# First attention: ScalarE takes the exponentials from the score bank, head by head

### What is the reference?

```python
def _L0_xattn_ref(q, k, v, mask, wq, wk, wv, wo, bo):      # q = layernorm(x), k = v = ctx_1024
    qh = (q @ wq).reshape(N, Lq, 16, 16)
    kh = (k @ wk).reshape(N, Lk, 16, 16)
    vh = (v @ wv).reshape(N, Lk, 16, 16)
    scores = jnp.einsum('nqha,nkha->nhqk', qh, kh)
    scores = jnp.where(mask == 0, jnp.float32(-10000000000.0), scores)
    attn = jax.nn.softmax(scores / math.sqrt(16), axis=-1)
    out = jnp.einsum('nhqk,nkha->nqha', attn, vh).reshape(N, Lq, 256)
    return out @ wo + bo

x = x + jnp.tanh(g_xattn[0]) * _L0_xattn_ref(_layernorm(x), ctx_1024, ctx_1024, mask, wq, wk, wv, wo, bo)
...   # seven more blocks
```

### What was edited?

VectorE only reduces each score bank to the negated maxima of its four heads. ScalarE takes the exponentials straight from the bank, in four instructions of 128 x 128, each with its head's negated maximum as the bias column. The scale of 1/4 moves into the copy of q (the two parity columns are multiplied by it once, at the start). A score bank is now handed back to TensorE by the last exponential and not by the subtraction; the maxima have four places rather than two; the tile `shifted` is gone.

```diff
--- before.py
+++ after.py
@@ -292,6 +292,7 @@
     NF = 3
     with ExitStack() as ctx:
         sb = core.sbuf_in(ctx)
+        by_bias = (0, 1, 2, 3)
         w = {n: sb(f"{tag}_{n}", [P, KT, D]) for n in ("wq", "wk", "wv", "wo")}
         bo = sb(f"{tag}_bo", [P, D])
         gated_bias = sb(f"{tag}_gated_bias", [P, D])
@@ -307,8 +308,7 @@
         qT = [sb(f"{tag}_qT{j}", [P, 2, KT, P]) for j in range(2)]
         kT = [sb(f"{tag}_kT{j}", [P, KT, P]) for j in range(2)]
         v32 = [sb(f"{tag}_v{j}", [P, KT * 4, 2, 32]) for j in range(2)]
-        top = sb(f"{tag}_top", [P, 2, 4])
-        shifted = [sb(f"{tag}_shifted{j}", [P, 4, P]) for j in range(2)]
+        top = sb(f"{tag}_top", [P, 4, 4])
         probs = [sb(f"{tag}_probs{j}", [P, 4, P]) for j in range(2)]
         probsT = [sb(f"{tag}_probsT{j}", [P, 4, 4, P]) for j in range(2)]
         inv_sum = sb(f"{tag}_inv_sum", [P, D])
@@ -317,7 +317,7 @@
         score_bank, front_bank, pT_bank, out_bank = bank[0:4], bank[4], bank[5:7], bank[7]
         s = core.sems_in(tag, NORM_SEMS + [
             "w_q", "w_k", "w_v", "w_o", "diag", "cleared", "parity", "ctx_in0", "ctx_in1", "mask_in0", "mask_in1",
-            "mask_add", "xn", "filled", "evicted", "scores", "maxed", "shifted", "exped", "pT", "pT_out", "pv",
+            "mask_add", "xn", "filled", "evicted", "scores", "maxed", "exped", "pT", "pT_out", "pv",
             "inv", "headsT", "projected", "updated", "passed", "gated_bias", "x_biased"])
 
         block = ctx.enter_context(nc.Block())
@@ -409,7 +409,7 @@
                 pe.wait_ge(s["mask_add"], b + 1)
                 for i in range(4):
 
-                    after(pe, s["shifted"], b * 4 + (i - 3))
+                    after(pe, s["exped"], b * 4 + (i - 3))
                     nc.tensor.matmul(score_bank[i][:, :].rearrange("p (h k) -> p h k", h=4), mask_diag[:, :],
                                      mask_add[j][:, None, :].to_broadcast([P, 4, P]), start=True, stop=False)
                 for t in range(KT):
@@ -515,10 +515,12 @@
 
             def exp(b, i):
 
-                act.wait_ge(s["shifted"], b * 4 + (i + 1))
+                act.wait_ge(s["maxed"], b * 4 + (i + 1))
                 after(act, s["pT"], b * 4 + (i - 1))
-                nc.scalar.activation(probs[i % 2][:, :, :], shifted[i % 2][:, :, :], ACT.Exp, scale=scale
-                                     ).then_inc(s["exped"], 1)
+                for h in range(4):
+                    t = nc.scalar.activation(probs[i % 2][:, h, :], score_bank[i][:, h * P:(h + 1) * P], ACT.Exp,
+                                             bias=top[:, i, h:h + 1])
+                t.then_inc(s["exped"], 1)
 
             def take_pT(j, b, i):
 
@@ -546,7 +548,7 @@
             finish_norm_scalar(core, act, s, temps)
             take(0, 0, T)
 
-            act.wait_ge(s["parity"], 1)
+            act.wait_ge(s["parity"], 2)
             take(0, 0, QK)
 
             act.wait_ge(s["cleared"], 2)
@@ -573,13 +575,8 @@
                 src = score_bank[i][:, :].rearrange("p (h k) -> p h k", h=4)
 
                 dve.wait_ge(s["scores"], b * 4 + (i + 1))
-                nc.vector.tensor_reduce(top[:, i % 2, :], src, AX.X, ALU.max).then_inc(s["maxed"], 1)
-
-                dve.wait_ge(s["maxed"], b * 4 + (i + 1))
-                after(dve, s["exped"], b * 4 + (i - 1))
-                nc.vector.tensor_tensor(shifted[i % 2][:, :, :], src,
-                                        top[:, i % 2, :][:, :, None].to_broadcast([P, 4, P]), ALU.subtract
-                                        ).then_inc(s["shifted"], 1)
+                after(dve, s["exped"], b * 4 + (i - 3))
+                nc.vector.tensor_reduce(top[:, i, :], src, AX.X, ALU.max, negate=True).then_inc(s["maxed"], 1)
 
             def take_heads(j, b):
 
@@ -617,6 +614,9 @@
 
             nc.vector.tensor_reduce(parity[:, :], core.ident[:, :].rearrange("p (i o c) -> p o i c", o=2, c=HD),
                                     AX.XY, ALU.add).then_inc(s["parity"], 1)
+
+            dve.wait_ge(s["parity"], 1)
+            nc.vector.tensor_scalar(parity[:, :], parity[:, :], scale, None, ALU.mult).then_inc(s["parity"], 1)
             finish_norm_vector(core, dve, s, temps)
             norm(0, 0)
             norm(1, 1)
```

### Where does the old version spend its time?

The page is one execution under the profiler, slowest core; times in us unless marked ns, Lnnn a source line. Parts: engine busy times, 40 slices in busy tenths (PEclk is TensorE's granted clock), DMA queues, the critical chain, the costliest instruction groups (busy, mean ns, idle before and its releaser), DMA issues. The chain is left out here.

```text
span 1750.6 us, 32018 instructions
## 1 busy us (share of the span) xinstructions
PE 1363.0 (78%) x10573; PEld 1142.5 (65%) x10583; DVE 945.1 (54%) x2320; ACT 677.0 (39%) x1346; POOL 359.0 (21%) x448
## 2 busy tenths in 40 slices
PE   4999747788699957999999989999898975000475
PEld 3777625578699945888888877788888974000243
DVE  3777654666422244555555548322222552889796
ACT  3555444330344412333333343345544335410375
POOL 1000000012122211222222222456556420000100
PEclk9999966888699977999999978899999989555698
DMA  3000020483111125111111020122222424201001
GB/s 98 15 18 18 1 88 1 156 285 66 49 37 36 31 69 184 46 46 45 45 45 46 0 85 1 49 81 81 78 75 80 135 103 130 34 10 52 0 1 49
DMA packets 96675, 108.07 MB, mean 62 GB/s; under 512 B 27808, under 2 KB 83872, under 8 KB 96288
## 3 DMA queue, kind: packets, MB, share of 16 engines
q1 hardware_dynamic: 83136, 77.63, 14.8%
q0 software_dynamic: 9792, 26.75, 5.0%
q10 hardware_dynamic: 3664, 2.63, 0.5%
HBM read 85.28 MB, written 20.71 MB: 61 GB/s over the span
## 5 line engine op out<-in xcount | busy, mean ns | idle before, releaser
L3523 PEld LDWEIGHTS L2f_bank<-L2f_xT,L2f_w_tile 128*128 128x128 f32 x1264 | 157.8, 196 | 20.1 <-issue 9.5
L3523 PE MATMUL L2f_bank<-L2f_xT,L2f_w_tile 128*128 128x128 f32 x1264 | 161.5, 281 | 11.3 <-ACT L2f_xT L3583 5.5
L769 POOL TENSOR_TENSOR L2x_probs<-L2x_probs,L2x_inv_sum 128x512 f32<-128x512 f32 x64 | 65.2, 1039 | 290.6 <-DVE L2x_inv_sum L1037 290.6
L3633 DVE TENSOR_TENSOR L2f_hT<-L2f_gate_h,L2f_bank 128x256 f32<-128x256 f32 x79 | 33.3, 421 | 162.5 <-ACT L2f_gate_h L3590 116.2
L3448 POOL DMA_INDIRECT L2f_y_rows<-L2f_xn,L2f_put_row x79 | 78.0, 987 | 87.3 <-DVE L2f_xn L3649 73.0
L3540 PE MATMUL L2f_bank<-L2f_w_down,L2f_hT 128*128 x316 | 82.7, 384 | 11.7 <-DVE L2f_hT L3633 9.6
L3577 ACT COPY L2f_w_tile<-L2f_w_up 128x1024 f32 x79 | 82.8, 1048 | 20.6 <-issue 19.7
L3523 PEld LDWEIGHTS L1f_bank<-L1f_xT,L1f_w_tile 128*128 128x128 f32 x736 | 88.0, 196 | 1.1
L3523 PE MATMUL L1f_bank<-L1f_xT,L1f_w_tile 128*128 128x128 f32 x736 | 88.1, 279 | 0.0
L1019 DVE TENSOR_REDUCE L2x_top<-L2x_bank 128x4 f32<-128x512 f32 x64 | 43.9, 686 | 79.5 <-PE L2x_bank L838 79.5
L3440 POOL DMA_INDIRECT L2f_rows<-L2f_x_rows,L2f_take_row x79 | 76.8, 972 | 44.7 <-DVE L2f_take_row L3423 21.3
(11 more groups left out here) (658 smaller groups left out, 3237.1 us busy)
## 6 DMA issues: line engine op xcount, KB each, us to landing
L1f_w_up<-in_L_ffn_w SPq DMA_DIRECT2D x16, 512.0 KB, 8.5
L1f_w_down<-in_L_ffn_w SPq DMA_DIRECT2D x16, 512.0 KB, 8.9
L2f_got<-L2f_y_rows SPq DMA_DIRECT2D x16, 512.0 KB, 4.3
L2f_w_up<-in_L_ffn_gate_w SPq DMA_DIRECT2D x16, 256.0 KB, 2.8
L2f_w_up<-in_L_ffn_up_w SPq DMA_DIRECT2D x16, 256.0 KB, 3.0
L2f_w_down<-in_L_ffn_down_w SPq DMA_DIRECT2D x16, 256.0 KB, 3.5
x<-in_x SPq DMA_DIRECT2D x4, 512.0 KB, 7.3
L0x_ctx<-in_ctx SPq DMA_DIRECT2D x16, 128.0 KB, 2.1
```

What stands on the lines that cost most here:

```text
L769: nc.gpsimd.tensor_tensor(probs[c][:, :, :], probs[c][:, :, :], inv_sum[:, c, :][:, :, None].to_broadcast([P, 4, P]), ALU.mult).then_inc(s ...
L3523: x = nc.tensor.matmul(products(j, m), w_tile[j][:, at:at + P], xT[j][:, k * P:(k + 1) * P], start=(k == 0), stop=(k == KT - 1))
L3633: nc.vector.tensor_tensor(hT[j][:, 0:F], gate_h[j][:, 0:F], bank[2 + j][:, F:2 * F], ALU.mult).then_inc(q["h"], 1)
```

### How fast was the old version?

| | us |
|---|---|
| median of 3 runs | 1751.02 (1749.89 to 1751.3) |
| the profiled execution's own time | 1752.36 |
| its span | 1750.6 |
| TensorE busy (PE) | 1363.0 (78%) |
| VectorE busy (DVE) | 945.1 (54%) |
| ScalarE busy (ACT) | 677.0 (39%) |

### What did the forecast say?

TensorE was taken to bound the first attention; 1.0 us for each of 16 batches, a little less in the first and last, adds 15.5 us to the kernel before, giving 1766.5 us, with a range of 1757 to 1775.

### Did it help?

| | before | after |
|---|---|---|
| median | 1749.25 us (10 runs, 1744.3 to 1752.83) | 1762.24 us (10 runs, 1758.75 to 1767.92) |
| the profiled execution's own time | 1752.36 us | 1763.74 us |
| its span | 1750.6 us | 1762.0 us |

What follows compares the result with a forecast made beforehand.

Steps and rivals of the forecast that it cites:

- TensorE bounds the stage, and VectorE's subtraction was not on its path: First attention: TensorE busy 131.88 of 143 us; ScalarE waited 2.98 us for the 0.69 us subtraction, TensorE did not.
- Four exponentials of 128x128 cost 1.14 us: ScalarE, per group of four heads: four with a bias column take 1.14 us, 0.5 us more than the single exponential.
- 1.0 us per batch, in two halves: The third exponential delays the copy of v by 0.5 us, the fourth delays the last transposes by another 0.5 us.
- The first two exponentials have slack: Per batch, the first no longer waits for the subtraction; the second nearly ends before the first transposes' result is copied.
- 16 batches at 1.0 us, a little less at the ends, so 15.5 us: First attention: 1.0 us lost in each of 16 batches, a little less in the first and last, 15.5 us in all.
- The way to the other side: TensorE's 0.8 us of waits per batch are VectorE's, and go with the subtraction: about 1740 us; faster by over 0.2%: 0.07.

### Why was the prediction right, and which term was mis-sized?

**The main cause.** The kernel got slower (1749.25 to 1762.24 us, ratio 1.0079, interval 1.0062 to 1.0095) because the exponentials of a batch's third and fourth score bank take 0.52 us longer each (four instructions of 128x128 with a bias column where one of 128x512 stood), at a place where TensorE waits for ScalarE. With four instructions for the third and fourth bank alone, and one for each of the others, the kernel took 1759.59 us and a batch 12.29 us, the same 12.29 as with the whole change; with four for the first and second bank alone it took 1742.82 us and a batch 11.37 us. Each of the two waits grew by what the exponentials ahead of it grew: with one exponential per bank read from the bank (about 0.06 us longer) by 0.06 us, with four from the bank without a bias (0.17) by 0.16 to 0.17, with four from SBUF without a bias (0.28) by 0.27 to 0.28, with the whole change (0.52) by 0.52. Most of the 0.52 us is the bias column: from the bank, four took 0.79 to 0.81 us without it and 1.14 to 1.17 with it.

**TensorE bounds the stage, and VectorE's subtraction was not on its path.** It held for the steady batches. ScalarE waited 2.98 us for the subtraction ahead of a batch's first exponential, but TensorE had other products to make meanwhile. With the subtraction gone and a single exponential per bank, TensorE's waits in a batch stayed at 0.47 and 0.45 us (0.41 and 0.39 before), and the period at 11.38 us (11.26 before). ScalarE's long wait looked like a gain and was slack. In the last batch it did not hold: there VectorE's subtractions were on the path.

**Four exponentials of 128x128 cost 1.14 us.** It held. The prediction priced them by the second layer's activations: the same shape, from PSUM, with a bias column (26.2 us for 92). Measured: 1.14 to 1.17 us. This is why the sum came near: the row chosen had every operand of the new instruction. Where the same price was laid on exponentials without a bias, it was wrong: with the exponential only split in four, from SBUF and with the subtraction kept, four took 0.91 us and the kernel 1754.60 us, where about 1777 was expected.

On the price of such an instruction the Trainium skill, "ScalarE: Activation LUTs", section "What ACT_TABLE_LOAD costs", says that each operand that is a pointer to a 128x1 column adds about 93 ns, and that instructions back to back overlap by about 93 ns. On the first the runs agree: 87 and 89 ns. On the second they show more: four of 296 ns in 0.79 us from the bank overlap by (4 x 0.296 - 0.79) / 3 = 0.13 us, four of 307 ns in 0.91 us from SBUF by 0.11 us; there the measurements decide.

**1.0 us per batch, in two halves.** It held: TensorE's wait ahead of the transposes of x grew from 0.41 to 0.93 us, its wait ahead of the last four transposes from 0.39 to 0.91, and the period of a batch from 11.26 to 12.29 us.

**The first two exponentials have slack.** It held: after the second bank's exponentials, ScalarE still waited 0.32 us for the first group's transposes. The slack was small. With the subtraction kept and the exponential split in four with a bias column, four took 1.28 us and used it up: the period rose to 12.96 us, the time to 1773.66.

**16 batches at 1.0 us, a little less at the ends, so 15.5 us.** This term was mis-sized: the stage from the first mask products to the last update of x took 13.4 us more (186.62 and 199.99 us). The times of whole executions could not show that by themselves, as 13.0 us lie between the medians and the ratio gives 13.8 with an interval from 10.8 to 16.6. The last batch did not lose, it gained 1.6 us (from its mask products to its update 18.11 us before, 16.49 after), since there no next batch covers the chain of maximum, subtraction, exponential and transposes: with three subtractions fewer ahead of it, VectorE's fourth maximum starts 6.21 us after the mask products and not 8.25. The batch before it, which has no more transposes of x, lost 0.3 us only (10.87 to 11.18 us); the wait ahead of its last transposes is 0.85 us in both. The sum should have been 1.03 us for some 14 batches, less 1.3 us for these two: 13.1 us. The forecast of 1766.5 us lies 4.3 us above the median of 1762.24; 1.8 us of this come from its starting point, 1751.02 us from three executions where ten gave 1749.25. Of the other 2.5 us the traces put 2.1 on this term (15.5 against 13.4), which is less than the interval of the ratio.

**The way to the other side**, that the waits were VectorE's handed on through ScalarE, with about 1740 us, did not come true: with one exponential per bank and no subtraction the kernel took 1744.19 us, 0.15% faster than before (interval 0.04 to 0.26%). The waits were there still (0.47 and 0.45 us), and the steady batches gained nothing; the last batch did (15.53 us against 18.11).

### What carries over to other kernels?

Before moving work from an idle-looking engine to another, find the places where the bounding engine waits for the receiver, and price what is added ahead of each; here 0.5 us was free twice per batch and paid in full twice. Splitting one activation into several for the sake of a bias column is paid twice, once in instruction count (from SBUF 0.64 us for one, 0.91 for four) and once in the column (87 to 89 ns for each). Price a new instruction by a row with the same operands, not the same shape alone, and price the last turns of a pipelined loop by themselves: in the last batch here the slack of the steady batches was missing, and it gained 1.6 us where they lost 1.03.

### What did the runs show of the hardware that was not expected?

Exponentials in a row ran faster with the score bank as source than with an SBUF tile: four in 0.79 against 0.91 us without a bias, 1.15 against 1.28 us with one, though one instruction by itself differed by 11 to 13 ns only (296 and 307, 383 and 396 ns). The kernels compared also differ in the scale, which is an immediate 1/4 with the tile and absent with the bank. It does not make the difference of one instruction, since the trace before has activations of 128x128 from SBUF without scale or bias at 309 to 310 ns (a square root, 16 times); whether it has a part in the overlap of four in a row no run shows.

A single exponential of 128x512 took 0.69 us from the bank with a bias and 0.63 us from SBUF without. The trace before has other activations of 128x512 from a bank without a bias, at 597 ns (L3241, 16 times, and L1554, 4 times). With the 87 ns of a column on top that gives an estimate of 0.68 us, so here too the bank looks like the quicker source and the bias like the cost.
